# A shorter first round over the token groups, and one transfer order at each turn

## The chip, the cores and the metric

The kernel runs on one core of a Trainium2 chip. The metric is the device time of one execution in microseconds (us), the median of three. The engines are TensorE (PE, with its weight loads as PEld), VectorE (DVE), ScalarE (ACT), GpSimd (POOL) and SyncE (SP), which here only issues transfers (SPq) and waits for semaphores. Sixteen DMA engines move the data.

## The reference

One transformer layer on x of 64 sequences x 64 tokens x 512: a conditioning product, attention with a per-head choice of keys and a residual, then a dense layer with a per-sequence low-rank adapter and a gated feed-forward network whose weights come as 4-bit codes with scales. The part that the change is in:

```python
Wg = dequant_nvfp4(gate_W_packed, gate_scales)      # 4096 x 512
Wu = dequant_nvfp4(up_W_packed, up_scales)          # 4096 x 512
Wd = dequant_nvfp4(down_W_packed, down_scales)      # 512 x 4096
gate = jnp.einsum('th,nh->tn', xt, Wg)              # xt: 4096 tokens x 512
up = jnp.einsum('th,nh->tn', xt, Wu)
gelu = jnp.tanh(0.7978845608028654 * (gate + 0.044715 * gate ** 3)) * gate * 0.5 + gate * 0.5
out = jnp.einsum('tn,hn->th', gelu * up, Wd)
x = x + out
```

## The kernel before

It has two stages. The token stage (up to about 755 us) runs 16 iterations over tiles of 256 tokens: conditioning, attention, residual, adapter. For each tile it leaves x1 in the output tensor and the hidden values, as seven combined matrices in a high and a low part, in `h_scratch`; each tile makes two halves of these (`h_out` is the one buffer, filled by ScalarE in `hidden_high`, completed by VectorE in `hidden_low`, stored by SyncE in `store_hidden`).

The feed-forward stage takes 4096 tokens as four groups of 1024 and the 4096 channels as 16 blocks of 256. One step is one block for one group: 64 steps. A unit n is half a step (NU = 128 units): seven products of six matmuls each on `bank_a`, `bank_b`, `bank_c` (the gate and up projections, a scheme with seven instead of eight products), with four chunks of the down projection of the step before between them (`down`, twelve matmuls per two chunks). Units 0 and 1 have no down chunks yet. ScalarE copies banks and applies the gelu, VectorE adds, multiplies and adds the down chunks to `acc`. Beside this VectorE and GpSimd turn the packed weights into blocks 3 to 15 and GpSimd stores them to `w_scratch` and `d_scratch`; blocks 0 to 2 are made in the token stage. VectorE makes a sixth of a block per unit, so block 3+i is ready about step 3+3i.

`VISITS` is the order of the steps: a list of (group, blocks). A visit is one entry; on entering it the seven matrices of its group must be loaded (`h_ahead`, four matrices, two buffers that alternate by visit; `h_once`, the three others, one buffer), and `acc` must be turned: each half of it is stored to the output and the next group's half is loaded.

All of these transfers are issued by SyncE, one after another in program order, and a wait of SyncE holds back all that is behind it. Its loop runs once per unit n, from the moment that unit n-1 is done (`p4_full`): the weights of unit n+1 (`load_gate_up`, gu_slot has two slots), then, where they fall due, `turn_acc` (wait for the adds, store half of acc, wait for that store, load the new half), `load_down` once per step, and `load_mat` for the next visit. Half SECOND of acc is turned in the second unit of a new visit (counted `since` = 1), half FIRST in the third (`since` = 2). TensorE waits for gu_slot at the start of each unit (L899).

Of the kernel before, what the change touches and what calls it, by code (L numbers as in the profile page):

```python
# [42 lines left out]
def build(nc, a, out):  # L43
# [5 lines left out]
    NT = B // NB  # L49
# [3 lines left out]
    AHEAD_MATS = 4  # L53
# [17 lines left out]
    with ExitStack() as ctx:  # L71
        def sem(name):
            return ctx.enter_context(nc.semaphore(name))
# [133 lines left out]
        residual_ready, x1_stored = sem("residual_ready"), sem("x1_stored")  # L207
        xa_hi, xa_lo = sem("xa_hi"), sem("xa_lo")
        h_combined, h_hi, h_lo = sem("h_combined"), sem("h_hi"), sem("h_lo")
        h_stored = [sem("h_stored0"), sem("h_stored1")]  # L210
# [35 lines left out]
        PRIMED = 1  # L246
# [40 lines left out]
        def raw_views(j):  # L287
            _, parts, cols, n = RAW[j]
            if cols is None:
# [10 lines left out]
        H_B11, H_B21, H_T2, H_T3, H_T1, H_B22, H_T4, H_B12 = range(NM + 1)  # L300


        VISITS = [(0, range(0, 3)), (1, range(0, 4)), (2, range(0, 5)), (3, range(0, 9)), (0, range(3, 12)),
                  (1, range(4, 16)), (2, range(5, 16)), (3, range(9, 16)), (0, range(12, 16))]
        STEPS = [(v, block) for v, (_, blocks) in enumerate(VISITS) for block in blocks]
        NV, NB2 = len(VISITS), len(STEPS)
        assert sorted((VISITS[v][0], block) for v, block in STEPS) == [(s, block) for s in range(NF) for block in range(NCP)]
        FIRST = [m == 0 or STEPS[m - 1][0] != STEPS[m][0] for m in range(NB2)]
        LAST = [m == NB2 - 1 or STEPS[m + 1][0] != STEPS[m][0] for m in range(NB2)]
        NU = 2 * NB2  # L310
        FIRST_HALF, SECOND_HALF = 0, 1
# [23 lines left out]
        def _(sp):  # L335
# [48 lines left out]
            def store_hidden(t, c):  # L384

                sp.wait_ge(h_lo, t * 2 + c + 1)
                passed()
                sp.dma_start(h_scr[t // NE, :, :, c, :, t % NE * P:(t % NE + 1) * P], h_out[:].bitcast(F32)).then_inc(h_stored[c], 16)
# [30 lines left out]
            def load_down(m):  # L419
                sp.dma_start(d_slot[m % 2][:].bitcast(F32), d_scr[STEPS[m][1]].rearrange("p n v k h -> p n v (k h)")).then_inc(d_ld[m % 2], 16)  # L420

            def load_mat(v, h):
                sp.dma_start(mat(v, h).bitcast(F32), h_scr[VISITS[v][0], :, h]).then_inc(h_ld[h], 16)

# [32 lines left out]
            for q in (SECOND_HALF, FIRST_HALF):  # L457
                load_acc(0, q)
            store_hidden(NT - 1, 0)

            def turn_acc(m, q):

                v = STEPS[m][0]
                sp.wait_ge(acc_added, 8 * m + (4 if q == SECOND_HALF else 8))
                passed()
                store_acc(v, q)
                if v + 1 < NV:
                    sp.wait_ge(acc_stored[q], (v + 1) * 16)
                    passed()
                    load_acc(v + 1, q)  # L470

            blocks_loaded = 1
            for n in range(1, NU):
                m, j = divmod(n, 2)
                v = STEPS[m][0]

                sp.wait_ge(p4_full, n)
                passed()
                if n + 1 < NU:
                    if STEPS[(n + 1) // 2][1] >= blocks_loaded:  # L480
                        blocks_loaded += 1
                        weights_stored(blocks_loaded)
                    load_gate_up(n + 1)
                if n == 1:
                    store_hidden(NT - 1, 1)
                if n == 2:
                    for q in h_stored:
                        sp.wait_ge(q, NT * 16)
                    sp.wait_ge(x1_stored, NT * 16 + PRIMED)
                if j == 1 and m >= 1 and LAST[m - 1]:  # L490
                    turn_acc(m - 1, SECOND_HALF)
                if j == 0:
                    if m >= 2 and LAST[m - 2]:
                        turn_acc(m - 2, FIRST_HALF)
                    if m >= 2:
                        sp.wait_ge(down_full, 8 * (m - 1))
                        passed()
                    load_down(m)

                since = n - 2 * next(k for k in range(NB2) if STEPS[k][0] == v)  # L500
                lead = since - (3 if len(VISITS[v][1]) > 3 else 2)
                if v + 1 < NV and 0 <= lead < AHEAD_MATS:
                    load_mat(v + 1, lead)
                if j == 1 and LAST[m] and v + 1 < NV:
                    for h, full in ((H_T1, p5_full), (H_B22, p3_full), (H_T4, p4_full)):
                        sp.wait_ge(full, n + 1)
                        passed()
                        load_mat(v + 1, h)
# [422 lines left out]
        def _(act):  # L931
# [77 lines left out]
            def hidden_high(t, c):  # L1009
                act.wait_ge(h_combined, (t * 2 + c) * 4 + 4)  # L1010
                if c == 1:
                    act.wait_ge(h_stored[0], (t + 1) * 16)
                elif t > 0:
                    act.wait_ge(h_stored[1], t * 16)
                act.activation(h_out[:, :, HI, :], h_mats[:, c, 0:NM, :], ACT.Copy).then_inc(h_hi, 1)
# [85 lines left out]
            def gelu_second(n):  # L1101
                act.wait_ge(p3_full, n + 1)
                if n >= 1:
                    act.wait_ge(inter_done[SECOND_HALF], n)
                act.activation(gate[:, SECOND_HALF], bank_a[n % 2][:], ACT.Gelu_apprx_tanh).then_inc(gelu_done[SECOND_HALF], 1)  # L1105

            def inter_high(n, q):
                m, j = divmod(n, 2)
                act.wait_ge(inter_done[q], n + 1)
                if m >= 1:  # L1110
                    act.wait_ge(down_full, 8 * (m - 1) + (4 if q == SECOND_HALF else 8))
                act.activation(inter_parts[:, j, HI, q], up[:, q], ACT.Copy).then_inc(inter_hi[q], 1)  # L1112

            for n in range(NU):
                copy_product(n, p1_full, copy_p1, p1_copied, gate_added[FIRST_HALF])
                copy_product(n, p6_full, copy_p6, p6_copied, up_added[FIRST_HALF])
                if n == 0:
                    hidden_high(NT - 1, 0)
                elif n == 1:
                    hidden_high(NT - 1, 1)  # L1120
                elif n % 2 == 0:
                    inter_high(n - 1, FIRST_HALF)
                copy_product(n, p5_full, copy_p5, p5_copied, up_added[SECOND_HALF])
                gelu_first(n)
                gelu_second(n)
                inter_high(n, SECOND_HALF)
                if n % 2 == 1:
                    inter_high(n - 1, FIRST_HALF)
# [4 lines left out]
        def _(dve):  # L1133
# [155 lines left out]
            def hidden_low(t, c):  # L1289
                dve.wait_ge(h_hi, t * 2 + c + 1)  # L1290
                dve.tensor_tensor(h_out[:, :, LO, :], h_mats[:, c, 0:NM, :], h_out[:, :, HI, :].bitcast(F32), ALU.subtract).then_inc(h_lo, 1)
# [94 lines left out]
            def gelu_times_up(n, q):  # L1386
                dve.wait_ge(gelu_done[q], n + 1)
                dve.wait_ge(up_added[q], n + 1)
                dve.tensor_tensor(up[:, q], gate[:, q], up[:, q], ALU.mult).then_inc(inter_done[q], 1)  # L1389
# [6 lines left out]
            def add_down(m, k):  # L1396
                if m < 0:
                    return
                q, e = (SECOND_HALF, k) if k < NE else (FIRST_HALF, k - NE)
                turn = 8 * m + k  # L1400
                if k % NE == 0:
                    dve.wait_ge(acc_ld[q], (STEPS[m][0] + 1) * 16)
                dve.wait_ge(down_full, turn + 1)
                dve.tensor_tensor(acc[:, q, e], down[turn % 4][:], acc[:, q, e], ALU.add).then_inc(acc_added, 1)  # L1404
# [7 lines left out]
            for n in range(NU):  # L1412
                m, j = divmod(n, 2)
                if n >= 1:
                    up_first(n - 1)
                    gelu_times_up(n - 1, FIRST_HALF)
                gate_first(n)
                if n == 0:
                    hidden_low(NT - 1, 0)
                dequantised(n - 1, DQ - 1, DQ)  # L1420
                dequantised(n, 0, 2)
                if n >= 1 and j == 0:
                    inter_low(n - 1, FIRST_HALF)
                dequantised(n, 2, 4)
                up_second(n)
                if n == 1:
                    hidden_low(NT - 1, 1)
                add_down(m - 1, NE * j)
                dequantised(n, 4, 6)
                add_down(m - 1, NE * j + 1)  # L1430
                dequantised(n, 6, 7)
                gelu_times_up(n, SECOND_HALF)
                add_down(m - 1, NE * j + 2)
                if j == 0:
                    add_down(m - 1, NE * j + 3)
                    inter_low(n, SECOND_HALF)
                else:
                    inter_low(n, SECOND_HALF)
                    add_down(m - 1, NE * j + 3)
                    inter_low(n - 1, FIRST_HALF)  # L1440
# [104 lines left out]
```

## Time and profile before

| | before |
|---|---|
| median of 3 runs | 2682.24 us (2681.47 to 2682.33) |
| profiled execution | 2682.33 us, span 2680.8 us |
| PE busy | 2572.0 us (96%) |
| DVE, ACT, POOL busy | 1963.3 (73%), 882.0 (33%), 977.0 us (36%) |
| moved by DMA | 562.27 MB, mean 210 GB/s |
| transfers of acc | 18 loads, 18 stores |
| transfers of h_ahead, h_once | 36, 27 |

The span runs from the first to the last instruction; the profiled execution's time lies 1.5 us above it. Busy shares are means over two stages with different limits, so the stage from 755 us on has to be read by itself. The median from issue to landing of a transfer includes what it waits for in the queue.

### The profile page before, as it was taken

To read this page: it belongs to the slowest core of one execution; us is meant where nothing else is said; L and a number is where in the kernel's file an instruction comes from. 1 tells how busy PE (TensorE), PEld (TensorE's weight loads), DVE (VectorE), ACT (ScalarE), POOL (GpSimd) and SP (SyncE) were. 2 spreads that over 40 slices of the span, in tenths; PEclk is the share of its full clock that TensorE was granted. 3 is DMA by queue.
4 is the path that set the end of the run, shared out by engine and by line. 5 is a ranking of instruction groups with operands and counts; after the bars stand their busy time and mean duration, and the time that the engine had idled before them with its cause. 6 is when DMAs were issued, how large, how long until landed. Compare 5 with 4: busy or idle time off the path is not lost.

```text
span 2680.8 us, 38725 instructions
## 1 busy us (share of the span) xinstructions
PE 2572.0 (96%) x13824; PEld 2163.0 (81%) x13824; DVE 1963.3 (73%) x3084; ACT 882.0 (33%) x1530; POOL 977.0 (36%) x1189
## 2 busy tenths in 40 slices
PE   5899999899889999999999999999999999999999
PEld 4788788788778888888888888888888888888887
DVE  6887878787768888888888888889754545454544
ACT  4445454444432222222222222222222222222222
POOL 3554435443445555545554555455500000000000
PEclk8999999999999999999999999999999999999999
DMA  3232222322598888786678667866557444565472
GB/s 121 77 102 93 91 97 91 105 78 92 188 335 315 331 322 327 275 336 236 242 276 330 242 239 279 324 243 238 208 191 276 186 156 150 220 244 194 175 260 102
DMA packets 167377, 562.27 MB, mean 210 GB/s; under 512 B 21784, under 2 KB 81048, under 8 KB 134560
## 3 DMA queue, kind: packets, MB, share of 16 engines
q1 hardware_dynamic: 131872, 458.10, 47.2%
q0 software_dynamic: 35328, 101.82, 10.2%
q8 instruction: 110, 1.80, 0.3%
q14 instruction: 67, 0.55, 0.1%
HBM read 427.27 MB, written 132.51 MB: 209 GB/s over the span
## 4 chain that ended last, share of the span: by engine, by line
PE 88%; DVE 8%; issue 2%; ACT 1%; SPq 0%; POOL 0%; DMA 0%; DVEq 0%; POOLq 0%; ACTq 0%
PE down L886 26%; PE bank_a L869 26%; PE bank_b L869 13%; PE proj L696 12%; PE bank_c L869 6%; PE scores L736 1%; PE pv L761 1%; PE scores L745 1%; DVE probs L1262 1%; DVE hs L1196 1%; DVE row_sum L1255 1%; DVE rope_sin L1216 1%; DVE row_max L1248 1%; ACT probsT L987 1%; DVE rope_in L1215 1%
## 5 line engine op out<-in xcount | busy, mean ns | idle before, releaser
L886 PE MATMUL down<-d_slot,inter_parts 128*128 128x512 f32 x3072 | 737.4, 389 | 0.0
L886 PEld LDWEIGHTS down<-d_slot,inter_parts 128*128 128x128 f32 x3072 | 576.6, 188 | 119.7
L1095 ACT ACTIVATE copy_p<-bank_a 128x512 f32<-128x512 f32 x384 | 229.7, 598 | 745.9 <-PE bank_a L869 745.9
L1404 DVE TENSOR_TENSOR acc<-down,acc 128x512 f32<-128x512 f32 x512 | 349.4, 686 | 67.4 <-PE down L886 60.1
L869 PE MATMUL bank_a<-h_ahead,gu_slot 128*128 128x512 f32 x1536 | 390.1, 389 | 2.5 <-ACT copy_p L1095 2.0
L869 PE MATMUL bank_a<-h_once,gu_slot 128*128 128x512 f32 x1536 | 390.0, 389 | 1.4 <-ACT copy_p L1095 1.4
L869 PEld LDWEIGHTS bank_a<-h_ahead,gu_slot 128*128 128x128 f32 x1536 | 288.1, 188 | 63.3 <-ACT copy_p L1095 2.9
L869 PEld LDWEIGHTS bank_a<-h_once,gu_slot 128*128 128x128 f32 x1536 | 288.1, 188 | 62.0 <-ACT copy_p L1095 2.2
L577 POOL TENSOR_TENSOR lut_v<-lut_v,signed_scale 128x512 f32<-128x512 f32 x96 | 123.9, 1290 | 422.1 <-DVE lut_v L1185 421.4
L1389 DVE TENSOR_TENSOR up<-gate,up 128x512 f32<-128x512 f32 x256 | 212.6, 830 | 88.9 <-ACT gate L1105 75.3
L1112 ACT ACTIVATE inter_parts<-up 128x512 fp32r<-128x512 f32 x256 | 160.3, 630 | 261.9 <-PE down L886 169.6
L1393 DVE TENSOR_TENSOR inter_parts<-up,inter_parts 128x512 fp32r<-128x512 f32 x256 | 186.9, 731 | 51.7 <-ACT inter_parts L1112 47.2
L562 POOL TENSOR_TENSOR w_parts<-lut_v,w_parts 128x512 fp32r<-128x512 f32 (+1 forms) x160 | 211.6, 1322 | 13.1
L1377 DVE TENSOR_TENSOR up<-bank_b,copy_p 128x512 f32<-128x512 f32 x128 | 87.8, 686 | 162.4 <-ACT copy_p L1095 141.0
L1105 ACT ACTIVATE gate<-bank_a 128x512 f32<-128x512 f32 x128 | 76.7, 599 | 374.5 <-PE bank_a L869 374.5
L869 PE MATMUL bank_b<-h_once,gu_slot 128*128 128x512 f32 x768 | 195.0, 389 | 0.0
L869 PE MATMUL bank_b<-h_ahead,gu_slot 128*128 128x512 f32 x768 | 194.9, 389 | 0.0
L869 PE MATMUL bank_c<-h_ahead,gu_slot 128*128 128x512 f32 x768 | 194.9, 389 | 0.0
L1370 DVE TENSOR_TENSOR gate<-bank_c,copy_p 128x512 f32<-128x512 f32 x128 | 88.5, 691 | 117.5 <-PE bank_c L869 114.3
L869 PEld LDWEIGHTS bank_b<-h_once,gu_slot 128*128 128x128 f32 x768 | 144.1, 188 | 30.3 <-DVE up L1377 0.4
L869 PEld LDWEIGHTS bank_c<-h_ahead,gu_slot 128*128 128x128 f32 x768 | 144.2, 188 | 30.0
L869 PEld LDWEIGHTS bank_b<-h_ahead,gu_slot 128*128 128x128 f32 x768 | 144.1, 188 | 30.0
(123 smaller groups left out, 3542.3 us busy)
## 6 DMA issues: line engine op xcount, KB each, us to landing
gu_slot<-w_scratch SPq DMA_DIRECT2D x128, 1792.0 KB, 7.6
d_slot<-d_scratch SPq DMA_DIRECT2D x64, 1024.0 KB, 9.8
w_scratch<-w_parts POOLq DMA_DIRECT2D x96, 512.0 KB, 4.3
h_ahead<-h_scratch SPq DMA_DIRECT2D x36, 1024.0 KB, 12.5
h_scratch<-h_out SPq DMA_DIRECT2D x32, 896.0 KB, 5.0
h_once<-h_scratch SPq DMA_DIRECT2D x27, 1024.0 KB, 7.9
acc<-out SPq DMA_DIRECT2D x18, 1024.0 KB, 5.5
out<-acc SPq DMA_DIRECT2D x18, 1024.0 KB, 11.6
```

What stands on the lines that cost most here:

```text
L562: pool.tensor_tensor(parts[:, :, LO, :], src, parts[:, :, HI, :].bitcast(F32), ALU.subtract).then_inc(w_step, 1)
L577: pool.tensor_tensor(lut_v[:, row], lut_v[:, row], signed_scale[:].bitcast(F32), ALU.mult).then_inc(w_step, 1)
L696: ins = pe.matmul(out_ap, lhsT, rhs, start=(start and n == 0), stop=(stop and n == len(pairs) - 1))
L869: ins = pe.matmul(bank[:], gu_slot[n % 2][:, w, u, c * P:(c + 1) * P], mat(v, h)[:, c, part, :], start=(start and c == 0 and i == 0), stop ...
L886: ins = pe.matmul(bank[:], inter_parts[:, j, u, q, e * P:(e + 1) * P], d_slot[m % 2][:, j, part, :], start=(j == 0 and i == 0), stop=(j == ...
L1095: act.activation(copy[:], bank_a[n % 2][:], ACT.Copy).then_inc(copied, 1)
L1112: act.activation(inter_parts[:, j, HI, q], up[:, q], ACT.Copy).then_inc(inter_hi[q], 1)
L1370: dve.tensor_tensor(gate[:, FIRST_HALF], bank_c[:], copy_p1[:], ALU.add).then_inc(gate_added[FIRST_HALF], 1)
L1377: dve.tensor_tensor(up[:, SECOND_HALF], bank_b[:], copy_p5[:], ALU.add).then_inc(up_added[SECOND_HALF], 1)
L1389: dve.tensor_tensor(up[:, q], gate[:, q], up[:, q], ALU.mult).then_inc(inter_done[q], 1)
L1393: dve.tensor_tensor(inter_parts[:, n % 2, LO, q], up[:, q], inter_parts[:, n % 2, HI, q].bitcast(F32), ALU.subtract) \
L1404: dve.tensor_tensor(acc[:, q, e], down[turn % 4][:], acc[:, q, e], ALU.add).then_inc(acc_added, 1)
```

## The change

The list of visits is new: eleven instead of nine, the first four with 3, 3, 3 and 7 blocks instead of 3, 4, 5 and 9. The last hidden store of the token stage, and the wait for all hidden and x1 stores, move from the units 1 and 2 to ahead of SyncE's loop, and the cast and the subtraction that feed that store move from unit 1 to unit 0 on ScalarE and VectorE. In SyncE's loop `load_down` goes ahead of the turn of the FIRST half, and the four `load_mat` for h_ahead are issued at `since` = 1 to 4 of every visit instead of 3 to 6 (2 to 5 in a visit of three steps).

```diff
-        VISITS = [(0, range(0, 3)), (1, range(0, 4)), (2, range(0, 5)), (3, range(0, 9)), (0, range(3, 12)),
-                  (1, range(4, 16)), (2, range(5, 16)), (3, range(9, 16)), (0, range(12, 16))]
+        VISITS = [(0, range(0, 3)), (1, range(0, 3)), (2, range(0, 3)), (3, range(0, 7)), (2, range(3, 7)), (1, range(3, 7)),
+                  (0, range(3, 13)), (1, range(7, 16)), (2, range(7, 16)), (3, range(7, 16)), (0, range(13, 16))]
...
             store_hidden(NT - 1, 0)
+            store_hidden(NT - 1, 1)
+            for q in h_stored:
+                sp.wait_ge(q, NT * 16)
+            sp.wait_ge(x1_stored, NT * 16 + PRIMED)
...
-                if n == 1:
-                    store_hidden(NT - 1, 1)
-                if n == 2:
-                    for q in h_stored:
-                        sp.wait_ge(q, NT * 16)
-                    sp.wait_ge(x1_stored, NT * 16 + PRIMED)
-                if j == 1 and m >= 1 and LAST[m - 1]:
-                    turn_acc(m - 1, SECOND_HALF)
                 if j == 0:
-                    if m >= 2 and LAST[m - 2]:
-                        turn_acc(m - 2, FIRST_HALF)
                     if m >= 2:
                         sp.wait_ge(down_full, 8 * (m - 1))
                         passed()
                     load_down(m)
+                    if m >= 2 and LAST[m - 2]:
+                        turn_acc(m - 2, FIRST_HALF)
+                elif m >= 1 and LAST[m - 1]:
+                    turn_acc(m - 1, SECOND_HALF)
...
-                lead = since - (3 if len(VISITS[v][1]) > 3 else 2)
-                if v + 1 < NV and 0 <= lead < AHEAD_MATS:
-                    load_mat(v + 1, lead)
+                if v + 1 < NV and 1 <= since <= AHEAD_MATS:
+                    load_mat(v + 1, since - 1)
```

On ScalarE `hidden_high(NT - 1, 1)` stands behind `gelu_second(0)` now, and on VectorE `hidden_low(NT - 1, 1)` behind the product of the second half of unit 0.

SyncE at the start of the feed-forward stage, before (h_scratch<-h_out are the two last hidden stores, gu_slot the weights of units 2, 3 and 4):

```order
154 L420 DMA d_slot<-d_scratch 128x2048
155 L426 DMA acc<-out 128x4x512 x2
156 L388 DMA h_scratch<-h_out 896x2x128
157 L417 DMA gu_slot<-w_scratch 128x3584
158 L388 DMA h_scratch<-h_out 896x2x128
159 L417 DMA gu_slot<-w_scratch 128x3584
160 L420 DMA d_slot<-d_scratch 128x2048
161 L423 DMA h_ahead<-h_scratch 128x2048
162 L417 DMA gu_slot<-w_scratch 128x3584
```

The same place after the change:

```order
154 L420 DMA d_slot<-d_scratch 128x2048
155 L426 DMA acc<-out 128x4x512 x2
156 L388 DMA h_scratch<-h_out 896x2x128 x2
157 L417 DMA gu_slot<-w_scratch 128x3584
158 L423 DMA h_ahead<-h_scratch 128x2048
159 L417 DMA gu_slot<-w_scratch 128x3584
160 L420 DMA d_slot<-d_scratch 128x2048
161 L423 DMA h_ahead<-h_scratch 128x2048
162 L417 DMA gu_slot<-w_scratch 128x3584
```

The second hidden store now stands ahead of the weights of unit 2, and a matrix of the next visit behind them.

SyncE at the first turn, before (out<-acc and acc<-out are the store and the reload of one half):

```order
172 L417 DMA gu_slot<-w_scratch 128x3584
173 L429 DMA out<-acc 128x4x512
174 L426 DMA acc<-out 128x4x512
175 L417 DMA gu_slot<-w_scratch 128x3584
176 L429 DMA out<-acc 128x4x512
177 L426 DMA acc<-out 128x4x512
178 L420 DMA d_slot<-d_scratch 128x2048
179 L417 DMA gu_slot<-w_scratch 128x3584
180 L423 DMA h_ahead<-h_scratch 128x2048
```

And after the change:

```order
171 L417 DMA gu_slot<-w_scratch 128x3584
172 L429 DMA out<-acc 128x4x512
173 L426 DMA acc<-out 128x4x512
174 L423 DMA h_ahead<-h_scratch 128x2048
175 L417 DMA gu_slot<-w_scratch 128x3584
176 L420 DMA d_slot<-d_scratch 128x2048
177 L429 DMA out<-acc 128x4x512
178 L426 DMA acc<-out 128x4x512
179 L423 DMA h_ahead<-h_scratch 128x2048
180 L417 DMA gu_slot<-w_scratch 128x3584
181 L423 DMA h_ahead<-h_scratch 128x2048
```

Each reload is followed by a matrix, and d_slot stands ahead of the second store.

## Rows read from the trace of the kernel before

**Rows 1.** Busy time by stretch: us, PE, PEld, DVE, ACT, POOL, PEclk, DMA share, GB/s.

```profile
800.00:1000.00 200.00, 200.00 (x884) 165.62 (x883) 175.38 (x255) 55.30 (x95) 109.08 (x133) 1.00 0.88 326
```

**Rows 2.** All waits of TensorE from 755 us on: us in total, times, longest.

```profile
PE bank_a L869 <- ACT copy_p L1095: 3.4, 4, 1.4
PE bank_a L869 <- issue: 0.5, 1, 0.5
```

**Rows 3.** ScalarE's timeline near 760 us: start, us, line, what.

```profile
760.15 0.94 ACT L1015 ACTIVATE h_out<-h_mats 128x896 fp32r<-128x896 f32 x1
```

**Rows 4.** Instructions of h_scratch, 762 to 763 us, and their landing.

```profile
L388 SPq DMA_DIRECT2D h_scratch<-h_out x1: 586/586/586, 762.3 to 762.3; - x1
...
DMA to landing us min/median/max: 8.4/8.4/8.4
```

**Rows 5.** The same for the last hidden store, 776 to 777 us.

```profile
DMA to landing us min/median/max: 5.4/5.4/5.4
```

**Rows 6.** The same for the 73 gu_slot loads from 800 to 1900 us.

```profile
DMA to landing us min/median/max: 6.9/8.2/13.9
```

**Rows 7.** TensorE's timeline at unit 2, with the wait before a row in brackets.

```profile
777.60 1.52 PE L869 MATMUL bank_a<-h_ahead,gu_slot 128*128 128x512 f32 x6
...
781.86 1.43 PE L869 MATMUL bank_a<-h_ahead,gu_slot 128*128 128x512 f32 x5 [1.38 <-ACT copy_p L1095]
```

**Rows 8.** SyncE's timeline at the first turn, 869 to 900 us.

```profile
869.94 0.79 SPq L429 DMA_DIRECT2D out<-acc  x1
883.24 0.37 SPq L426 DMA_DIRECT2D acc<-out  x1
883.72 0.44 SPq L420 DMA_DIRECT2D d_slot<-d_scratch  x1
884.27 0.36 SPq L417 DMA_DIRECT2D gu_slot<-w_scratch  x1
884.68 0.73 SPq L423 DMA_DIRECT2D h_ahead<-h_scratch  x1
899.23 0.33 SPq L417 DMA_DIRECT2D gu_slot<-w_scratch  x1
```

**Rows 9.** Landing of the acc, d_slot, gu_slot, h_ahead issued at 883.24 to 884.68.

```profile
DMA to landing us min/median/max: 5.9/5.9/5.9
...
DMA to landing us min/median/max: 7.9/7.9/7.9
...
DMA to landing us min/median/max: 13.3/13.3/13.3
...
DMA to landing us min/median/max: 16.3/16.3/16.3
```

**Rows 10.** Landing of the gu_slot loads issued at 1003.95 and at 1423.48 us.

```profile
DMA to landing us min/median/max: 12.1/12.1/12.1
...
DMA to landing us min/median/max: 13.1/13.1/13.1
```

**Rows 11.** SyncE's timeline at the unit after that, near 1438 us.

```profile
1437.79 0.33 SPq L417 DMA_DIRECT2D gu_slot<-w_scratch  x1
```

**Rows 12.** The page: GpSimd's busy tenths in 40 slices of 67 us.

```profile
POOL 3554435443445555545554555455500000000000
```

**Rows 13.** Landing of the gu_slot load issued at 2380.27 us.

```profile
DMA to landing us min/median/max: 9.7/9.7/9.7
```

**Rows 14.** TensorE's timeline and granted clock after a wait, and without one.

```profile
37.31 4.59 PE L696 MATMUL proj<-wv,hs 128*128 128x256 f32 x24 [3.68 <-ACT rope_in L959]
...
38.00:39.00 1.00, 1.00 (x7) 1.00 (x6) 0.96 (x2) 0.97 (x1) 1.00 (x3) 0.50 0.03 8
...
658.49 3.11 PE L696 MATMUL proj<-wv,hs 128*128 128x256 f32 x24
```

**Rows 15.** The page: issues of two kinds, count, KB each, median us to landing.

```profile
gu_slot<-w_scratch SPq DMA_DIRECT2D x128, 1792.0 KB, 7.6
h_ahead<-h_scratch SPq DMA_DIRECT2D x36, 1024.0 KB, 12.5
```

More of the change, by code:

```diff
@@ L1118, in _ @@
                     hidden_high(NT - 1, 0)
-                elif n == 1:
-                    hidden_high(NT - 1, 1)
                 elif n % 2 == 0:
@@ L1125, in _ @@
                 gelu_second(n)
+                if n == 0:
+                    hidden_high(NT - 1, 1)
                 inter_high(n, SECOND_HALF)
@@ L1425, in _ @@
                 up_second(n)
-                if n == 1:
-                    hidden_low(NT - 1, 1)
                 add_down(m - 1, NE * j)
@@ L1432, in _ @@
                 gelu_times_up(n, SECOND_HALF)
+                if n == 0:
+                    hidden_low(NT - 1, 1)
                 add_down(m - 1, NE * j + 2)
```

## The prediction, on record before the changed kernel ran

> **What bounds the kernel now.** I read first the busy time of each engine in stretches. From 800 us on, TensorE is busy in every microsecond, at the full granted clock, 884 matmuls in 200 us, while the 16 DMA engines are at a share of 0.88 [rows 1]. The waits of TensorE from 755 us to the end come second: 3.4 us for ScalarE's copies and 0.5 us of issue, nothing else [rows 2]. So the feed-forward stage is one unbroken row of matmuls, and 3.9 us is all that a new order can take out of it. The change touches only this stage: the products per block are the same, and blocks arrive early enough today (no matmul waits for weights), while the new table asks for blocks 3 to 6 only at steps 12 to 15 instead of 6 to 18. The question is therefore not what it saves but whether some operand now comes late. For that I read third the order in which SyncE issues transfers, and when each lands.
>
> Names: a step is one block of weights for one group of tokens, a unit n is half a step, a visit a run of steps on one group. Unit n+1's weights (1792 KB in gu_slot) are asked for when unit n begins, since only then is the slot free, and are needed when unit n ends. A unit is 14.96 us (SyncE's requests at 884.27 and 899.23) [rows 8]. Each visit is entered with a turn: both halves of acc are stored, awaited and reloaded, one per unit, with SyncE standing still meanwhile.
>
> **The change part by part.**
> 1. *The last hidden store comes forward, and SyncE awaits it.* Before, SyncE asked for the weights of unit 2 at 766.5 us, when unit 0 was done, and awaited the hidden stores only later. Now the request stands behind the second store and behind the wait for both. The chain: the first store is issued at 762.32 and lands 8.4 us later, at 770.7 [rows 4]. ScalarE may refill h_out only then; its cast takes 0.94 us [rows 3], to 771.7. VectorE's subtraction took 1.09 us in its old place; I take 1.1 us, to 772.9. SyncE issues the store at 773.0, and it lands after 5.4 us, as the same store did in its old place [rows 5], at 778.4. The weights are asked for at 778.6. The bulk of weight loads lands in 6.9 to 13.9 us with a median of 8.2 [rows 6]; nothing of SyncE's is ahead of this one, so I take 8.2: 786.8. Unit 2 began at 777.60 and had a wait of 1.38 us for ScalarE inside [rows 7], which vanishes as ScalarE is long done. Net 786.9 - 777.6 - 1.4 = 7.9 us; with 6.9 us it is 6.6, with 13.9 us 13.6. The moved cast and subtraction push unit 1 back by some 3 us too, but that lies inside the same wait and costs nothing more. Behind ScalarE's waiting cast stand the copy for unit 1, behind VectorE's the add for its third bank: both only TensorE waits for, and it has nothing to win.
> 2. *In a turn, the load of d_slot goes ahead of the store of the first acc half, and a load of the next visit's matrix goes behind each reload.* Before, the matrices waited until unit 3 of a visit (unit 2 of a visit of three steps). Take the first turn in the old trace. Store at 869.94, lands at 883.24; then acc, d_slot, gu_slot (884.27), h_ahead go out [rows 8] and land 5.9, 7.9, 13.3 and 16.3 us after their issue [rows 9]: 889.1, 891.6, 897.6, 901.0, in order of issue. The gu_slot is needed at 899.2, a slack of 1.6 us. So one MB costs 2.5 us (d_slot behind acc) to 3.4 us (h_ahead behind gu_slot). Now 1 MB of matrix (issued after the reload of the second acc half) and 1 MB of d_slot run ahead of that store, so it lands 2.5 + 3.4 = 5.9 us later, and SyncE, which stands behind it, issues the next gu_slot that much later, after acc and again a matrix, which takes the place that d_slot had. TensorE waits 5.9 - 1.6 = 4.3 us. The same subtraction at the other turns of that phase, where weights are still being made: the slackest lands 12.1 us after its issue, 14.96 - 12.1 = 2.9 us of slack, so at most 3.0 us of wait; since SyncE was free there before the unit began, I take half, 1.5. The tightest, issued at 1423.5, lands after 13.1 us [rows 10] and is needed at 1437.8 [rows 11]: slack 1.2, wait 4.7 us. Five such turns stand in the old trace, four of them tight; the mean of four at 4.4 and one at 1.5 is 3.8 us.
> 3. *Eleven visits instead of nine: ten turns instead of eight.* GpSimd works until slice 29 of 40, about 1943 us [rows 12]. The new turns come after steps 3, 6, 9, 16, 20, 24, 34, 43, 52, 61; at 29.9 us a step from 755 us the first seven fall before that, three after it. In the late phase the tightest weights of a turn land after 9.7 us [rows 13], a slack of 5.3 us, nearly the 5.9: I take nothing for these three. Seven times 3.8 is 26.6 us; bounds are 0 (if a turn does not slip) and 41 us (5.9 each, no slack).
> 4. *The clock after a wait.* After a wait of 3.68 us the 24 matmuls that took 3.11 us elsewhere took 4.59, at a granted clock of 0.50, the 1.2 GHz level [rows 14]: 1.5 us. The new waits at unit 2 and at six of the seven turns are as long: 7 x 1.5 = 10.5 us; at least nothing, if waits amid dense matmuls don't lower it (none of that length is in the old trace), at most 8 x 1.5 = 12.
> 5. *The moved subtraction* frees VectorE 1.1 us in unit 1, in the cover of part 1. The first acc half, 5.9 us later, lands at 895.0 while VectorE wanted it at about 892.4: it waits 2.6 us there, in the unit before TensorE's own wait, which covers it. Without that cover it would be what holds the copies for TensorE.
>
> The sum: 7.9 + 26.6 + 10.5 = 45.0 us. The profiled execution has a span of 2680.8 us and a time of 2682.33 us, which is the median of the runs (2682.24) within 0.1 us. 2682.3 + 45 = 2727 us.
>
> The Trainium skill, in DMA: Bandwidth & Descriptors, section Bandwidth, measures 425 GB/s for a 16 MB transfer, by which a MB would cost an estimated 2.5 us also behind weights. The trace agrees for d_slot and not for the matrix, where GpSimd's stores run beside it. By that figure a turn slips by 5.0 us instead of 5.9 and the sum is about 6 us less, 2721.
>
> **Rivals.**
> *Only the start costs.* If a turn's slip stays under the slack (say the matrix adds little since transfers overlap), part 1 and one dip remain: 7.9 + 1.5, 2691.7 us. For it: the slack of 2.9 us at one old turn [rows 10]. Against it: SyncE demonstrably stands still until the store lands.
> *Short visits fill the DMA engines.* A visit moves seven matrices and four acc halves beyond what its steps need, 11 transfers of 1.049 MB [rows 15]. Visits of 4 and 5 steps become visits of 3: in 200 us, 6.7 steps, there are 2.2 visits instead of 1.5, so up to 8 MB or 40 GB/s more. Today's 200 us moved 326 GB/s at a share of 0.88 [rows 1], so 366 GB/s would be 0.99. Against it: one visit of three steps ran today without a wait, and a wait of TensorE itself lowers the demand. If the bursts do spill over, the weights of the units before come late as well: one more wait of 3.5 us and a dip at four early turns, 20 us more, 2747 us.
> *Transfers do not queue behind each other.* Were each landing time a transfer's own, the first store would land in 5.4 us and the weights in 6.9: cast at 767.8, store at 770.0, landed 775.4, weights at 782.5, 3.5 us net of the old wait, 5 with a dip, and turns free: 2687.2 us, which is not slower by what can be told. It decides from a start below 5.4 us. For it: nothing forbids a later transfer to end first. Against it: the four landings of [rows 9] lie in order of issue, and grow with what is ahead. The Trainium skill, same page, section Queues, rings and completion order, says that descriptors are taken up in ring order but a later one may finish first. The trace sides with the first half of it.
> *The order does nothing harmful.* All 3.9 us of waits could go: 2678.4 us. It needs weights for unit 2 in spite of the wait in front of them; the chain in part 1 speaks against it.
>
> **How the numbers follow.** My forecast has 0.66, only the start 0.11, full DMA engines 0.16, no queueing 0.04, harmless 0.03. Within 0.2% (5.4 us) is what a measurement here can't tell from no change: only the last two are there, with 0.01 for more than that gained. The forecast's own range is 2700 to 2745, from the bounds of parts 1, 3 and 4. With most of both slower rivals it becomes 2690 to 2752.
>
> **What would show it.** Right: TensorE waits about 9 us in sum before unit 2 (its first product near 787 us) and at the fifth unit of each of visits 2 to 8, with gu_slot loads issued some 5 us after the unit in front began, h_scratch landing before the third gu_slot request; ten turns; the granted clock near 0.5 for some 3 us after each; no waits after 1990 us. Wrong: TensorE's first product of unit 2 before 783, turns without idle time, waits at units other than the fifth (then the queue is full, not late), or waits for VectorE's acc adds instead of for a load.

## The result: 2.5% slower, and where the profile puts it

| | before | changed |
|---|---|---|
| median | 2682.28 us | 2748.64 us (2748.01 to 2751.52) |
| ratio | | 1.0248, 95% interval 1.023 to 1.0266 |
| profiled span (its execution) | 2680.8 us (2682.33) | 2744.1 us (2745.64) |
| first product of the feed-forward stage | 755.26 us | 753.62 us |
| that stage, to the end of the span | 1925.5 us | 1990.5 us |

The forecast was 2727 us. Its own range was 2700 to 2745, and 2690 to 2752 with room for the slower rivals; the measured 2748.64 lies above the first and inside the second. Lines of the changed kernel's page, engines first, then one group of matmuls and the issues of acc:

```profile
span 2744.1 us, 38773 instructions
PE 2588.6 (94%) x13824; PEld 2171.9 (79%) x13824; DVE 1964.2 (72%) x3084; ACT 881.2 (32%) x1530; POOL 977.2 (36%) x1189
L866 PE MATMUL bank_a<-h_ahead,gu_slot 128*128 128x512 f32 x1536 | 402.8, 399 | 46.8 <-DMA gu_slot<-w_scratch 43.4
acc<-out SPq DMA_DIRECT2D x22, 1024.0 KB, 5.9
```

The number of matmuls is the same. TensorE is busy 16.6 us longer and idle 46.7 us longer. The mean of the group of matmuls shown above rose to 399 ns; it was 389. Waits of TensorE from 750 us on (in total, times, longest), to be set against [rows 2]:

```profile
PE bank_a L866 <- DMA gu_slot<-w_scratch: 43.4, 10, 7.1
PE bank_a L866 <- ACT copy_p L1092: 4.2, 3, 2.8
PE bank_a L866 <- issue: 0.5, 1, 0.5
```

The first line is new: TensorE waited ten times for weights. The timeline shows where (start, duration, what, the wait before it in brackets). The first two rows are the start, the others the turns:

```profile
770.24 2.93 PE L866 MATMUL bank_a<-h_ahead,gu_slot 128*128 128x512 f32 x6 [2.85 <-ACT copy_p L1092]
...
784.49 2.93 PE L866 MATMUL bank_a<-h_ahead,gu_slot 128*128 128x512 f32 x6 [4.75 <-DMA gu_slot<-w_scratch]
...
913.43 2.93 PE L866 MATMUL bank_a<-h_ahead,gu_slot 128*128 128x512 f32 x6 [6.20 <-DMA gu_slot<-w_scratch]
...
992.58 1.65 PE L866 MATMUL bank_a<-h_ahead,gu_slot 128*128 128x512 f32 x6 [2.54 <-DMA gu_slot<-w_scratch]
...
1013.23 2.93 PE L866 MATMUL bank_a<-h_ahead,gu_slot 128*128 128x512 f32 x6 [5.37 <-DMA gu_slot<-w_scratch]
...
1112.17 2.93 PE L866 MATMUL bank_a<-h_ahead,gu_slot 128*128 128x512 f32 x6 [6.17 <-DMA gu_slot<-w_scratch]
...
1325.63 1.65 PE L866 MATMUL bank_a<-h_ahead,gu_slot 128*128 128x512 f32 x6 [0.98 <-DMA gu_slot<-w_scratch]
...
1451.48 2.93 PE L866 MATMUL bank_a<-h_ahead,gu_slot 128*128 128x512 f32 x6 [5.88 <-DMA gu_slot<-w_scratch]
...
1559.04 1.66 PE L866 MATMUL bank_a<-h_ahead,gu_slot 128*128 128x512 f32 x6 [0.44 <-DMA gu_slot<-w_scratch]
...
1581.44 2.93 PE L866 MATMUL bank_a<-h_ahead,gu_slot 128*128 128x512 f32 x6 [7.13 <-DMA gu_slot<-w_scratch]
...
1886.84 2.93 PE L866 MATMUL bank_a<-h_ahead,gu_slot 128*128 128x512 f32 x6 [3.93 <-DMA gu_slot<-w_scratch]
```

Ten of these rows have a wait for weights, the sum is 43.4 us. Seven of the ten are the fifth unit of visits 2 to 8, two (2.54 and 0.44 us) the fourth unit of such a visit, and one (4.75 us) is unit 2, at the start. After the last row there is none: the three turns without GpSimd's work are free. A row with 2.93 us instead of 1.52 to 1.66 ran at the 1.2 GHz level (granted clock 0.50).

SyncE's timeline at the start of the stage and at the first turn (start, time to issue, what), beside [rows 8]:

```profile
770.39 0.59 SPq L388 DMA_DIRECT2D h_scratch<-h_out  x1
775.54 0.35 SPq L417 DMA_DIRECT2D gu_slot<-w_scratch  x1
...
876.44 0.38 SPq L426 DMA_DIRECT2D acc<-out  x1
876.87 0.50 SPq L423 DMA_DIRECT2D h_ahead<-h_scratch  x1
877.47 0.37 SPq L417 DMA_DIRECT2D gu_slot<-w_scratch  x1
877.95 0.82 SPq L420 DMA_DIRECT2D d_slot<-d_scratch  x1
878.88 0.69 SPq L429 DMA_DIRECT2D out<-acc  x1
898.35 0.38 SPq L426 DMA_DIRECT2D acc<-out  x1
...
900.05 0.51 SPq L417 DMA_DIRECT2D gu_slot<-w_scratch  x1
...
907.32 0.33 SPq L417 DMA_DIRECT2D gu_slot<-w_scratch  x1
```

At the start the weights of unit 2 are asked for at 775.54, 21.9 us after the stage's first product; before it was 11.3 us (766.53 - 755.26). At the turn the store of 878.88 landed 19.5 us later instead of 13.3, so the next weights were asked for at 900.05. The unit in front of them had begun 14.96 us before 907.3, at 892.3: 7.8 us late, where before they were on time. The weights landed 13.3 us after they were asked for, at 913.4, as the timeline of TensorE says too:

```profile
DMA to landing us min/median/max: 13.3/13.3/13.3
```

The whole stage from both sides: waits grew from 3.9 to 48.1 us, by 44.2. TensorE's busy time in it grew by 20.8 us (in the token stage of this run it was 4.2 us less than before), as these two stretches show (us, PE busy first), before and changed:

```profile
755.00:2676.00 1921.00, 1916.63 (x8448) 1585.15 (x8448) 1390.27 (x2034) 529.48 (x900) 653.28 (x790) 1.00 0.68 250
```

```profile
753.00:2739.00 1986.00, 1937.47 (x8449) 1597.76 (x8448) 1388.52 (x2034) 528.94 (x900) 652.19 (x790) 0.99 0.68 253
```

44.2 and 20.8 make 65.0 us, which is what the stage grew by.

### The profile page after: what moved, and what is told of

The parts are those of the page before. It is cut to its first block, busy times and chain, and to the rows that moved or that the text cites. A ratio compares the mean times of both kernels' runs of the same rounds, so it can differ in the third digit from the quotient of the medians.

```text
span 2744.1 us, 38773 instructions
## 1 busy us (share of the span) xinstructions
PE 2588.6 (94%) x13824; PEld 2171.9 (79%) x13824; DVE 1964.2 (72%) x3084; ACT 881.2 (32%) x1530; POOL 977.2 (36%) x1189
## 3 DMA queue, kind: packets, MB, share of 16 engines
q1 hardware_dynamic: 138112, 481.17, 48.1%
## 4 chain that ended last, share of the span: by engine, by line
PE 75%; DMA 11%; DVE 8%; issue 2%; ACT 2%; SPq 1%; POOL 0%; DVEq 0%; ACTq 0%; POOLq 0%
PE bank_a L866 22%; PE down L883 21%; PE proj L693 11%; PE bank_b L866 11%; DMA out<-acc 7%; PE bank_c L866 6%; DMA gu_slot<-w_scratch 4%; PE scores L733 1%; PE pv L758 1%; PE scores L742 1%; DVE probs L1259 1%; DVE hs L1193 1%; DVE rope_sin L1213 1%; DVE row_sum L1252 1%; DVE rope_in L1215 1%
## 5 line engine op out<-in xcount | busy, mean ns | idle before, releaser
L866 PE MATMUL bank_a<-h_ahead,gu_slot 128*128 128x512 f32 x1536 | 402.8, 399 | 46.8 <-DMA gu_slot<-w_scratch 43.4
L866 PEld LDWEIGHTS bank_a<-h_ahead,gu_slot 128*128 128x128 f32 x1536 | 295.1, 193 | 113.3 <-DMA gu_slot<-w_scratch 47.6
L866 PE MATMUL bank_c<-h_ahead,gu_slot 128*128 128x512 f32 x768 | 201.7, 399 | 0.0
```

The lines of the kernel that those rows point to most:

```text
L866: ins = pe.matmul(bank[:], gu_slot[n % 2][:, w, u, c * P:(c + 1) * P], mat(v, h)[:, c, part, :], start=(start and c == 0 and i == 0), stop ...
```

## The experiments

The moment at which the stage's first product starts varied from 750.95 to 758.08 us over the profiled runs, though no kernel changed what comes before. So the table gives the stage alone, from that product to the end of the span, next to the ratio of the timed runs. The stage and the waits are those of one profiled execution of each kernel, the ratio is of four runs or more: a few microseconds between two stage figures prove nothing where the ratios do not differ too.

| kernel | ratio to before (95%) | stage over before | waits for gu_slot |
|---|---|---|---|
| changed | 1.0248 (1.023 to 1.0266) | +64.9 us | 43.4 us, 10 |
| new visits only | 1.0022 (1.0012 to 1.0032) | +5.5 | 3.1, 2 |
| new order only | 1.0144 (1.0126 to 1.0162) | +35.8 | 26.6, 6 |
| new start only | 1.0043 (1.0026 to 1.006) | +9.8 | 4.7, 1 |
| changed, turn first | 1.025 (1.0233 to 1.0267) | +68.4 | 45.7, 9 |
| changed, late matrices | 1.0095 (1.0078 to 1.0112) | +26.9 | 15.4, 4 |
| before, matrices one unit early | 1.0048 (1.0031 to 1.0065) | +9.0 | 5.8, 5 |
| before, matrices two units early | 1.0145 (1.0128 to 1.0162) | +41.2 | 29.6, 5 |
| before, d_slot first | 1.0001 (0.9991 to 1.0011) | +3.3 | 2.1, 3 |
| new start without the await | 1.0016 (1.0006 to 1.0025) | +3.9 | 1.8, 1 |
| changed, matrices from ScalarE | 1.0223 (1.0195 to 1.0251) | +62.9 | 37.3, 13 |

**Which part costs.** The three parts of the change, one at a time.

```diff
-        VISITS = [(0, range(0, 3)), (1, range(0, 4)), (2, range(0, 5)), (3, range(0, 9)), (0, range(3, 12)),
...
+        VISITS = [(0, range(0, 3)), (1, range(0, 3)), (2, range(0, 3)), (3, range(0, 7)), (2, range(3, 7)), (1, range(3, 7)),
...
```

> The kernel before with the new list of eleven visits and nothing else; the turns and the matrix loads keep their old order. Theory A (the order of transfers makes the weights late): the old order had 1.2 to 2.9 us of slack at a turn and keeps it, so ten turns cost 0 to 1 us each; 2682 to 2690 us, ratio 1.000 to 1.003. Rival B (short visits fill the DMA engines): most of the 55 us of the turns is here, above 2720 us.

Ratio 1.0022. Two waits, at turns after visits of three steps:

```profile
895.85 1.66 PE L869 MATMUL bank_a<-h_ahead,gu_slot 128*128 128x512 f32 x6 [1.01 <-DMA gu_slot<-w_scratch]
...
988.00 2.11 PE L869 MATMUL bank_a<-h_ahead,gu_slot 128*128 128x512 f32 x6 [2.09 <-DMA gu_slot<-w_scratch]
989.91 2.70 PE L869 MATMUL bank_c<-h_ahead,gu_slot 128*128 128x512 f32 x6
```

Both are the fifth unit of a visit of three steps, where the old rule already puts a matrix into the turn. After the second wait the clock fell: the next product took 2.70 us. Theory A fits, and rival B in its large form fell: the shorter visits alone cost 5.5 us, not 55.

The new order in SyncE's loop, of which only the added lines are shown:

```diff
...
+                    if m >= 2 and LAST[m - 2]:
+                        turn_acc(m - 2, FIRST_HALF)
+                elif m >= 1 and LAST[m - 1]:
+                    turn_acc(m - 1, SECOND_HALF)
...
+                if v + 1 < NV and 1 <= since <= AHEAD_MATS:
+                    load_mat(v + 1, since - 1)
```

> The kernel before with the new order in SyncE's loop (d_slot ahead of the turn, a matrix behind each reload), nine visits as before and the old start. Theory A: the five turns before GpSimd ends wait 5 us each and pay a dip of 2 to 3 us, 35 to 40 us in all; 2717 to 2722 us, ratio 1.013 to 1.015. Rival B: less than 10 us, as the visits are as long as before.

Ratio 1.0144, at the upper edge of theory A. Waits 5.63, 2.39, 5.97, 6.75 and 5.68 us at the five turns (and one of 0.16): the turn that had the most slack in [rows 10] waits least.

The third part, the new start, alone (in the diff of the change the lines with `store_hidden`, `h_stored` and `x1_stored`, and the cast and the subtraction moved to unit 0):

> The kernel before with the last hidden store and SyncE's wait for it moved ahead of the loop, and the cast and subtraction moved to unit 0; all else as before. Theory A: unit 2 begins 8.5 us later, one wait of 1.4 us goes, two dips of 1.6 and 2.9 us come: plus 10 us, 2692 us, ratio 1.0037. Rival (the late weights of unit 2 are caught up later, since nothing behind them is tight): under 4 us.

Ratio 1.0043 and 9.8 us in the stage, as theory A had it. TensorE's row at unit 2:

```profile
785.92 2.92 PE L867 MATMUL bank_a<-h_ahead,gu_slot 128*128 128x512 f32 x6 [4.71 <-DMA gu_slot<-w_scratch]
```

The parts add to 5.5 + 35.8 + 9.8 = 51.1 us against 64.9. The rest, 13.8 us, is not shown by a run of its own; it fits the two turns that the new visits add in the early phase, at the 7.2 us that a turn costs with the new order (35.8 by five).

**Is it d_slot or the matrices?** The prediction had given each its own share of the slip.

```diff
+                if j == 1 and m >= 1 and LAST[m - 1]:
+                    turn_acc(m - 1, SECOND_HALF)
                 if j == 0:
+                    if m >= 2 and LAST[m - 2]:
+                        turn_acc(m - 2, FIRST_HALF)
...
                     load_down(m)
-                    if m >= 2 and LAST[m - 2]:
-                        turn_acc(m - 2, FIRST_HALF)
-                elif m >= 1 and LAST[m - 1]:
-                    turn_acc(m - 1, SECOND_HALF)
```

> The changed kernel with the load of d_slot behind the turn of the first acc half again, as before; the matrices stay early. Theory A: one of the two extra MB ahead of the second store is gone, so a turn slips 3 to 4 us instead of 7 and the seven waits fall from 5.1 to about 2 us, mostly below what makes the clock fall: 30 us less than the changed kernel, about 2718 us, ratio to before 1.013. Rival (the matrices alone do it, d_slot is hidden): within 5 us of the changed kernel, 2744 us or more.

Ratio 1.025: theory A missed by 30 us, and the rival was right in its number. With the turn first the store did land sooner (16.3 us at the first turn instead of 19.5), but d_slot then stood behind it, ahead of the weights. At the first turn the weights were issued 1.8 us earlier (898.26 instead of 900.05, in a run whose stage began 1.5 us later) and took 16.7 us instead of 13.3:

```profile
DMA to landing us min/median/max: 16.7/16.7/16.7
```

At this turn the MB is paid on one side of the store or on the other. From this came theory C, which the next runs put to the test: what stands on the queue between one weight load and the next counts, wherever it stands.

```diff
-                if v + 1 < NV and 1 <= since <= AHEAD_MATS:
-                    load_mat(v + 1, since - 1)
+                lead = since - (3 if len(VISITS[v][1]) > 3 else 2)
+                if v + 1 < NV and 0 <= lead < AHEAD_MATS:
+                    load_mat(v + 1, lead)
```

> The changed kernel with the matrix loads at the old units again (from the fourth unit of a visit, the third in visits of three steps); d_slot stays ahead of the turn, the visits and the start are the new ones. Theory C, formed after the run with the turn first: what counts is how many bytes stand between two weight loads on the one queue, not their order, so d_slot is free and the two matrices are the whole cause. Then this is the new visits (+6) and the new start (+10) alone: 2698 to 2702 us, ratio 1.006 to 1.008. Rival (d_slot ahead of the store costs its own 2.5 us a turn): 2715 us or more.

Ratio 1.0095, between the two expectations: theory C missed by some 7 us. 38 us of the 65 are gone, but 11.6 us more are left than start and visits explain. All waits at turns but one are in visits of three steps, where the old rule leaves one matrix inside the turn: 3.52 and 4.82 us, where the new visits alone had 1.01 and 2.09:

```profile
912.79 2.93 PE L867 MATMUL bank_a<-h_ahead,gu_slot 128*128 128x512 f32 x6 [3.52 <-DMA gu_slot<-w_scratch]
...
1010.31 2.68 PE L867 MATMUL bank_a<-h_ahead,gu_slot 128*128 128x512 f32 x6 [4.82 <-DMA gu_slot<-w_scratch]
```

There the waits are 2.5 and 2.7 us longer with d_slot ahead of the store, the one difference in the order of these turns; the start differs too.

> The kernel before with the four matrix loads one unit earlier in visits of more than three steps (third to sixth unit): one matrix is inside the turn's two units instead of none, behind the second reload and the next weights' predecessor. Theory C: one MB of 2.5 to 3.5 us against a slack of 1.2 to 2.9 us, so four turns wait 1 to 2 us each and the clock stays up: plus 4 to 8 us, 2688 us, ratio 1.0015 to 1.003. Rival (a wait and a dip as soon as any matrix is there): plus 20 us.

> The kernel before with the four matrix loads at the second to fifth unit of every visit, the turn and d_slot in their old order: two matrices inside the turn's two units. Theory C (bytes on the queue between two weight loads): as with the whole new order, since d_slot's place does not matter there: 2715 to 2722 us, ratio 1.0125 to 1.0145, five waits of about 5 us. Rival (d_slot ahead of the store is a part of the cause): 2705 us or less.

> The kernel before with only d_slot moved ahead of the turn, no matrix inside a turn. Theory C: same bytes between the weight loads as before, so no wait: 2683 us, ratio 0.999 to 1.001. Rival (a transfer ahead of the store costs more than one behind it, 2.5 us a turn as seen in the visits of three steps): 1 us of wait at four turns, ratio 1.0015 to 1.003.

The edits in the kernel before are `since - 2` and `since - 1` for `lead` in every visit, and `load_down` ahead of `turn_acc`. The waits for gu_slot of these three, of matrices one unit early, then two, then d_slot first:

```profile
PE bank_a L869 <- DMA gu_slot<-w_scratch: 5.8, 5, 2.1
```

```profile
PE bank_a L868 <- DMA gu_slot<-w_scratch: 29.6, 5, 7.4
```

```profile
PE bank_a L869 <- DMA gu_slot<-w_scratch: 2.1, 3, 1.0
```

With one matrix inside the turn a turn waits 1.2 us on the mean, with two 5.9 us, and d_slot's place alone gives 0.7 us at three turns, which the timed runs can't tell from nothing. So the matrices are the cause: without the new place of d_slot they give the whole effect of the new order (ratio 1.0145 against 1.0144). The first matrix is partly covered by the slack, the second goes beyond it. But the two differ in place too: the one that `since - 2` adds stands behind the awaited store, the other ahead of it. No run has the other alone, so whether its number or its place counts is open. Theory C was too simple as well: in visits of three steps d_slot's place does show. Elsewhere it can't be told from nothing: its stage figures differ by +3.3, -5.4 and -3.5 us (alone, with two matrices, in the changed kernel), but the ratios of these pairs are 1.0001 against 1, 1.0144 against 1.0145 and 1.0248 against 1.025. One matrix cost the stage 9.0 us, and 12 us by the medians, where 4 to 8 were expected; its waits are 5.8 us, and one of them was followed by slow matmuls:

```profile
1446.29 2.60 PE L869 MATMUL bank_a<-h_ahead,gu_slot 128*128 128x512 f32 x6 [2.07 <-DMA gu_slot<-w_scratch]
```

**What the wait at the start costs.** Against the kernel with the new start only:

```diff
             store_hidden(NT - 1, 0)
             store_hidden(NT - 1, 1)
-            for q in h_stored:
-                sp.wait_ge(q, NT * 16)
-            sp.wait_ge(x1_stored, NT * 16 + PRIMED)
...
+                if n == 2:
+                    for q in h_stored:
+                        sp.wait_ge(q, NT * 16)
+                    sp.wait_ge(x1_stored, NT * 16 + PRIMED)
```

> The kernel with the old visits and turns and the new start, except that SyncE awaits the hidden and x1 stores at unit 2 as before instead of ahead of its loop. Theory A (the chain store, wait, request): the weights of unit 2 are asked for 4.5 us earlier, behind the store still in flight, and land 2 to 3 us earlier: of the 10 us of the start 5 to 7 remain, ratio 1.002 to 1.003. Rival (the queue is busy with the store anyway, the wait costs nothing): 10 us as with the wait, ratio 1.004.

Ratio 1.0016; TensorE's wait at unit 2 fell from 4.71 to 1.76 us, and no slow clock followed that one:

```profile
784.23 1.65 PE L868 MATMUL bank_a<-h_ahead,gu_slot 128*128 128x512 f32 x6 [1.76 <-DMA gu_slot<-w_scratch]
```

SyncE's await was 5.9 of the 9.8 us in the stage, more than the 3 to 5 expected: about 3 us of TensorE's wait went, and with it the slow matmuls behind it, which measured 2.9 us in the changed kernel.

**Does another queue help?**

```diff
...
+                if n == 1:
+                    for q in h_stored:
+                        act.wait_ge(q, NT * 16)
+                if v + 1 < NV and 1 <= since <= AHEAD_MATS:
+                    h = since - 1
+                    act.dma_start(mat(v + 1, h).bitcast(F32), h_scr[VISITS[v + 1][0], :, h]).then_inc(h_ld[h], 16)
```

> The changed kernel with the four early matrix loads issued by ScalarE, at the same units, instead of behind SyncE's reloads. Theory C in its form 'in one queue each transfer waits for those ahead': the weights no longer stand behind a matrix, and a turn waits 1 to 3 us instead of 5; 2710 to 2725 us. Rival (all queues share the same engines, so the bytes cost the same wherever they are issued): 2740 us or more.

Ratio 1.0223, nearly the changed kernel: the rival was right. Its four runs spread more than the others (one at 2734.46 us, three from 2745.17 to 2747.45), and the edit adds something of its own: ScalarE now awaits the hidden stores in unit 1, and there TensorE waits 1.88 us for ScalarE's copy, where it was 0.69. The waits for weights became more and shorter (13 instead of 10, 37.3 us instead of 43.4). At the first turn the first reload of acc took 11.5 us to land instead of 7.4, and the store behind it 21.0 us instead of 19.5. The Trainium skill, DMA: Bandwidth & Descriptors, section Issuing engines are not separate DMA queues, says that transfers started by different engines run on the same 16 DMA engines. This run agrees, with 1.0223 against 1.0248.

No experiment gave a version faster than the one before. It left TensorE only 3.9 us of waits in the stage, and none of the variants took out more than one of those.

## Why the prediction was right or wrong, step by step

**Bound.** The stage before was an unbroken row of matmuls [rows 1, 2], so only a new wait could lengthen it by much. That held: no variant was faster.

**The start.** Forecast 7.9 us and a dip of 1.5; measured 7.1 us (unit 2 begins 30.87 instead of 22.34 us after the stage's first product, less the old wait of 1.38 us) and a dip of 2.9 us. The chain ran as written: the first store landed after 7.5 us instead of 8.4 and the second after 4.9 instead of 5.4, both a little faster than taken, and the weights after 8.9 instead of 8.2, a little slower. The moved cast did cost something by itself: TensorE waited 2.85 us for ScalarE in unit 1 and lost 1.4 us to the clock, all of it inside the 7.1 us. SyncE's await is shown to be the larger part.

**The turns.** The place was right (fifth unit, seven early turns, none late), the size was not. The waits at the seven fifth units are 35.7 us, 5.1 each, for 3.8 forecast. The term that was mis-sized is the slip of the store: 5.9 us taken, 7.0 measured (SyncE was released 0.95 us before the unit's start in the old trace, 6.1 us after it in the new one). From that release to the request for weights it took another 1.7 us instead of 1.0, with a matrix issued between, so the weights slipped by 7.7 us. The working took 2.5 us for d_slot and 3.4 for the matrix from landings behind the store, and used them ahead of it. Two further waits of 3.0 us, in the unit before, stand where a matrix goes behind the first reload, which the working had not set against that unit's slack. Why they are as long is not shown: with the turn first, and the same matrix there, that unit waits 0.25 us in all.

**The cause within the turn.** The prediction charged d_slot and the matrix alike. The runs show the two matrices as the cause and d_slot's place as nearly free in visits of the old length: with the matrices alone the five turns wait 29.6 us, with d_slot's place alone three wait 2.1 us. This is the step that was wrong in kind and not only in size; the sum held up only because d_slot's MB is paid on the other side of the store when it isn't paid ahead of it.

**The clock.** Forecast 1.5 us for each of seven dips. Six turns had one, at 2.7 us each (20.8 us more busy time in the stage, of which the start has 1.4 and 2.9, leaves 16.5; a small part of it isn't the clock, as the first product after a wait measures 1.65 us instead of 1.52 even at the full clock). With 9.0 forecast, this is 7.5 of the 20 us that were missing. The one wait amid the token stage was too short a sample: there the clock was low for 3 us, here for 3 to 6.

**VectorE.** Waiting for acc was put at 2.6 us a turn and covered. In the changed kernel it is 20.3 us in six waits, up to 5.7, larger than thought:

```profile
DVE acc L1401 <- DMA acc<-out: 20.3, 6, 5.7
```

But TensorE never waited for VectorE. That it stays covered without the wait for weights was not tried.

**The rivals.** "Only the start costs" fell with the new order alone. "Short visits fill the DMA engines" fell as the main cause (5.5 us alone), though its total, 2747 us, was nearest to the time; its sign, waits at other units, showed twice with 3.0 us. "No queueing" fell with the landings at the turn, and "harmless" with the result.

In the sum: 10.0 us at the start (9.4 forecast), 38.6 us of waits at turns (26.6), 16.5 us of slow matmuls after them (9.0), 65.1 in all against 45.0. All three terms were too small. That 2748.64 us still lies in the range of 2690 to 2752, 3.4 us under its end, is in part luck: the room above 2745 was there for full DMA engines and a dip at four early turns, and not for what filled it.

## What to carry to other kernels

Where one queue feeds the engine that sets the time, count the bytes that it carries between two loads with a deadline, and compare them with the slack that the landings show. A prefetch moved earlier is not free if it lands in a stretch that is already full: here one matrix made a turn wait 1.2 us and two 5.9 us. Moving them to another queue did not make room. A wait of TensorE can cost more than its length: in these runs every one of 2.69 us and more, and some from 1.88 us on, was followed by matmuls at the lower clock, so price both.

## What the runs showed of the hardware that was not expected

- In the feed-forward stage of all these kernels, every wait of 2.69 us and more was followed by a granted clock of 0.50, the 1.2 GHz level, for about 3 to 6 us. Shorter waits went either way: it fell after 1.88, 1.90, 2.07, 2.09, 2.43 and 2.49 us and stayed up after 1.76, 2.25, 2.35, 2.39 and 2.54 us, so the length of the wait alone doesn't settle it. Sometimes it fell only about 1 us after the matmuls had begun again, as before the row of 2.70 us above. In the changed kernel (granted clock third from the end, then DMA share, GB/s) after the wait of 6.20 us:

```profile
914.00:915.00 1.00, 1.00 (x4) 0.78 (x3) 0.00 (x0) 0.00 (x0) 0.00 (x0) 0.50 1.04 442
...
917.00:918.00 1.00, 1.00 (x6) 0.80 (x5) 0.02 (x1) 0.00 (x0) 0.00 (x0) 1.00 1.00 430
```

- While the late weights of the first turn were in flight, from 900 to 913 us, the 16 DMA engines were full, at 387 GB/s, more than any slice of 67 us shows, and in the stretch above, just after the landing, at 430 to 442. What the weights wait behind is a full set of engines, not an idle one:

```profile
900.00:913.00 13.00, 7.23 (x32) 5.64 (x31) 7.78 (x13) 1.97 (x4) 1.99 (x3) 0.88 1.00 387
```
- Issuing the matrices from ScalarE instead of SyncE left the time nearly unchanged: 2745.5 us against 2748.6.
- The end of the unchanged token stage varied by 7.1 us over the profiled runs (750.95 to 758.08 us), which is as much as some of these parts cost.
